# Mask added by 32x32 products, and work and loads of the adapter sum moved between queues, in a gated cross-attention block with a mixed-adapter layer

## The chip, the cores and the metric

One Trainium2 chip, eight NeuronCores, one program on all of them. Each core has 512 of the 4096 tokens and shares nothing with the others but the memory. The metric is the device time of the slowest core in microseconds (us). Engines are named as in the profile: PE is TensorE (PEld its weight loads), DVE VectorE, ACT ScalarE, POOL GpSimd, SP SyncE.

## The reference, cut to what matters

```python
def ref(x, ctx, mask, Wq, Wkv, Wproj, bproj, W, b, ids, weights, g0, g1):
    q = heads(layernorm(x) @ Wq)               # 16 heads of 32
    k, v = heads(ctx @ Wkv)                    # 128 context rows
    s = where(mask, -max, q @ k.T * 32**-0.5)
    o = softmax1(s) @ v                        # softmax over the row padded with a 0
    x = x + tanh(g0) * (o @ Wproj + bproj)
    Wm = sum_k weights[k] * W[ids[k]]          # 8 of 32 adapters, each 512x512
    bm = sum_k weights[k] * b[ids[k]]
    return x + tanh(g1) * (layernorm(x) @ Wm.T + bm)
```

All is float32. Most products split an operand into a high part of type fp32r and a low part (the rest), and add three products: high by high, low by high, high by low.

## The kernel before, in words

A core has 512 tokens, in four tiles of 128, and works on the 16 heads in four groups of four. For each group g the steps form a chain: the queries of the group (`queries`, L698, PE), their copy to SBUF (`keep_q`, L334, ACT), the mask and the scores in the four PSUM banks `sc` (`masks`, L726, and `scores`, L730, PE), the maximum of each token (`quarter_maxima`, L464, DVE; `turn`, L742, PE; `maxima`, L469, DVE), its subtraction by a product into the same banks (`subtract_maxima`, L746, PE), the exponentials in two halves, A and B, of two heads each (`exponentials`, L351, ACT), and then the mask and scores of group g + 1 into the banks that have come free. The numerators and sums of a group (L753, L771, PE) are divided on DVE (`invert_sums`, `divide`). Then come the projection in 48 products (`project`, L789), the second layer norm, the transposes and the products with the mixed adapter (`adapt_0`, `adapt`), and the stores.

The mask is data, since 0 and 1 become 0 and -1e38: a 128x512 tile in bf16, made once by POOL (L246) from bytes that come with the constants, and added to each head's bank by a product with a 128x128 unit matrix (L728). That product is the first into its bank, so it also clears it. A group has four such products: two heads after exponentials A, two after B.

The order of each engine's work is written out by hand, one list for each engine, and each engine goes through its list in order. An instruction that waits for a semaphore holds everything behind it.

- SP's queue of loads (L211 to L217): x in two parts, `first` (context, the keys' and queries' weights of group 0), `second`, `third`, the bias of the projection, `wp_sb` (its weights), `wv_sb` (the values' weights). ACT loads the constants, `small`.
- POOL's queue: the reciprocal deviations, then `load_adapter(k)` (L226), an indirect DMA of one adapter of 128 x 2048 float32 (1.05 MB). Adapters 0, 1 and the adapters' bias and 2 are issued as soon as `second` has landed and the indices are there, then the projection's bias is scaled (L263), and adapter k is issued when adapter k - 3 has landed (L265 to L267). Behind them stand `add_scaled` (L273), `low_outputs` (L269, the low part of the attention's output, which the projection's third products need) and two DMAs that add adapter 7 to the sum (L287).
- ACT scales adapters 0, 3 and 5 whole (`scale_adapter`, L338), 7 in halves and half of 6; DVE adds 1, 2 and 4 to adapter 0 in halves of 1024 columns (`add_adapter`, L496). POOL adds 5 and half of 6 to adapter 3.
- The high parts of `wp_sb` are made by ACT (`high_projection`, L378), the first half in front of `keep_q(1)` and the exponentials of group 0 (L386), the second at L393; the low parts by DVE (`low_projection`, L579), at L584 and L592.

In ACT's list `scale_adapter(0)` (L396) stands in front of `keep_q(2)` and the exponentials of group 1. In DVE's list the adapter halves (1, both) and (2, first) stand ahead of `quarter_maxima(2)` (L596), and (2, second) and (4, both) and `invert_sums(0)` ahead of `quarter_maxima(3)` (L602).

## Time and profile before

| | us |
|---|---|
| median of the three runs shown | 84.05 (84.01 to 91.5) |
| the profiled execution's own time | 84.08 |
| its span, core 2, the slowest | 82.2 |
| spans of the other cores | 80.6 to 81.8 |

| engine, core 2 | busy us | share of the span | instructions |
|---|---|---|---|
| PE | 74.5 | 91% | 398 |
| PEld | 48.4 | 59% | 400 |
| DVE | 64.2 | 78% | 106 |
| ACT | 39.4 | 48% | 55 |
| POOL | 35.9 | 44% | 41 |

The span is the time from a core's first instruction to its last; the profiled execution's own time is 1.9 us longer than the longest span. All times inside the trace count from the core's first instruction. In a row of the timeline the first number is the start, the second the duration of the group of instructions, x the count, and the bracket says how long the engine had been idle before and what ended that.

### The profile page before, as it was taken

How to read it: one execution, taken by the hardware profiler on the slowest of the kernel's cores; microseconds unless marked ns; L12 is line 12 of the kernel's file. 1: busy time of each engine (PE TensorE's matmuls, PEld its weight loads, DVE VectorE, ACT ScalarE, POOL GpSimd, SP SyncE). 2: the span in 40 equal slices, each digit the busy share in tenths (PEclk: the TensorE clock that was granted, in tenths of full speed). 3: DMA queues.
4: the chain of work that ended last, by engine and by line, in shares of the span. 5: the costliest groups of instructions: out<-in, count | busy, mean ns of one | idle time of the engine just before them, and what ended most of it. 6: DMA issues, size and time to landing. Idle time of an engine off the chain costs nothing.

```text
span 82.2 us, 1116 instructions; the slowest of 8 cores (80.6 to 82.2 us)
## 1 busy us (share of the span) xinstructions
PE 74.5 (91%) x398; PEld 48.4 (59%) x400; DVE 64.2 (78%) x106; ACT 39.4 (48%) x55; POOL 35.9 (44%) x41
## 2 busy tenths in 40 slices
PE   2999889979998999999999699999999997999960
PEld 2777559937775586556423111488688444867850
DVE  2008995829799779997999799999879998976640
ACT  4100774760299585509766519950800955062000
POOL 2007850187500136544440696998190000399700
PEclk9999999999999999999999999999999999999999
DMA  0899999999999999979999950069900000000651
GB/s 8 205 237 301 283 291 303 313 333 379 319 319 331 322 344 303 327 291 343 279 299 295 363 203 4 0 126 193 191 0 0 0 0 0 0 8 0 255 191 64
DMA packets 3493, 16.49 MB, mean 201 GB/s; under 512 B 408, under 2 KB 792, under 8 KB 2080
## 3 DMA queue, kind: packets, MB, share of 16 engines
q0 software_dynamic: 1472, 9.45, 38.0%
q1 hardware_dynamic: 1872, 6.82, 25.9%
q10 hardware_dynamic: 144, 0.15, 0.9%
q8 instruction: 3, 0.05, 0.3%
q14 instruction: 2, 0.02, 0.1%
HBM read 14.32 MB, written 1.05 MB: 187 GB/s over the span
## 4 chain that ended last, share of the span: by engine, by line
PE 42%; DMA 21%; DVE 14%; ACT 5%; issue 5%; SPq 5%; POOL 3%; POOLq 1%; DVEq 0%
DMA wp_sb<-in_wproj 21%; PE sc L802 7%; PE b L802 6%; PE b L711 5%; PE sc L941 4%; PE b L721 4%; PE b L929 3%; POOL x_sb L297 3%; DVE adapter L504 3%; DVE quarter_max L466 3%; PE sc L738 3%; ACT probs L354 2%; PE sc L728 2%; DVE shift_row L475 2%; DVE lo L518 1%
## 5 line engine op out<-in xcount | busy, mean ns | idle before, releaser
L229 POOL DMA_INDIRECT adapter<-in_ffn_w,w_index x8 | 10.2, 1270 | 18.2 <-DMA adapter<-in_ffn_w,w_index 13.2
L466 DVE TRANSPOSE_TENSOR_REDUCE quarter_max<-sc 128x64 f32<-128x2048 f32 x4 | 9.2, 2298 | 2.0 <-PE sc L738 2.0
L277 POOL TENSOR_TENSOR adapter<-adapter 128x1024 f32<-128x1024 f32 x3 | 7.1, 2379 | 6.0 <-ACT adapter L340 3.9
L297 POOL TENSOR_TENSOR x_sb<-x_sb,bias_f 128x512 f32<-128x512 f32 x4 | 5.1, 1289 | 9.4 <-DVE lo L518 9.4
L815 PE MATMUL b<-shift_row 128*128 128x512 f32 x22 | 7.8, 532 | 1.4 <-DVE shift_row L547 1.4
L340 ACT ACTIVATE adapter<-adapter,mix 128x2048 f32<-128x2048 f32 x3 | 6.0, 2007 | 5.1 <-DMA adapter<-in_ffn_w,w_index 5.1
L815 PEld LDWEIGHTS b<-shift_row 128*128 128x128 f32 x22 | 5.9, 273 | 3.0 <-DVE shift_row L547 1.4
L354 ACT ACTIVATE probs<-sc 128x1024 f32<-128x1024 f32 x6 | 5.8, 1026 | 3.5 <-PE sc L749 3.5
L504 DVE SCALAR_TENSOR_TENSOR adapter<-adapter,mix 128x1024 f32<-128x1024 f32 x6 | 7.3, 1272 | 0.0
L447 DVE BATCH_NORM_STATS2 bn<-x_sb 128x6 f32<-128x512 f32 x4 | 2.7, 686 | 4.8 <-DMA x_sb<-in_x 4.8
L738 PE MATMUL sc<-q_sb,k_sb 32*128 32x512 f32 x32 | 4.6, 640 | 0.5 <-issue 0.5
L728 PE MATMUL sc<-mask_bf,eye_bf 128*128 128x512 bf16 x14 | 4.2, 380 | 0.6 <-ACT probs L354 0.4
L271 POOL TENSOR_TENSOR o_lo<-o_sb,o_hi 128x512 fp32r<-128x512 f32 x3 | 4.1, 1484 | 1.0 <-ACT o_hi L384 1.0
L721 PE MATMUL b<-wv_sb,first_sb 128*128 128x256 f32 x16 | 4.3, 392 | 0.0
L380 ACT CAST wp_hi<-wp_sb 128x1024 fp32r<-128x1024 f32 x2 | 2.1, 1048 | 4.0 <-DMA wp_sb<-in_wproj 4.0
L384 ACT CAST o_hi<-o_sb 128x512 fp32r<-128x512 f32 x4 | 2.5, 618 | 2.9 <-DVE o_sb L493 2.9
L941 PE MATMUL sc<-adapter,probs 128*128 128x512 f32 x8 | 3.7, 602 | 0.0
L721 PEld LDWEIGHTS b<-wv_sb,first_sb 128*128 128x128 f32 x16 | 2.9, 189 | 1.4 <-issue 1.0
L711 PE MATMUL b<-hi 128*128 128x512 f32 x12 | 3.7, 427 | 0.0
L455 DVE TENSOR_TENSOR lo<-b,hi 128x512 fp32r<-128x512 f32 x4 | 2.8, 690 | 1.1 <-ACT hi L328 1.1
L711 PE MATMUL b<-hi,lo 128*128 128x512 f32 x12 | 3.6, 407 | 0.0
L711 PE MATMUL b<-lo,hi 128*128 128x512 f32 x12 | 3.5, 398 | 0.0
(136 smaller groups left out, 178.4 us busy)
## 6 DMA issues: line engine op xcount, KB each, us to landing
x_sb<-in_x SPq DMA_DIRECT2D x2, 512.0 KB, 6.3
second_sb<-in_second SPq DMA_DIRECT2D x1, 1024.0 KB, 12.9
wp_sb<-in_wproj SPq DMA_DIRECT2D x1, 1024.0 KB, 17.4
wv_sb<-in_wv SPq DMA_DIRECT2D x1, 1024.0 KB, 22.6
adapter<-adapter POOLq DMA_DIRECT2D x2, 512.0 KB, 5.5
first_sb<-in_first SPq DMA_DIRECT2D x1, 768.0 KB, 10.1
out<-x_sb SPq DMA_DIRECT2D x3, 256.0 KB, 2.3
third_sb<-in_third SPq DMA_DIRECT2D x1, 512.0 KB, 13.8
```

The costliest lines, as they stand in the source:

```text
L229: nc.gpsimd.indirect_dma_start(out=adapter[k], out_offset=None, in_=ffn_w, in_offset=bass.IndirectOffsetOnAxis(ap=w_index[:, k:k + 1], axi ...
L277: nc.gpsimd.tensor_tensor(adapter[3][:, columns_of(i)], adapter[3][:, columns_of(i)], adapter[k][:, columns_of(i)], ALU.add).then_inc(pool ...
L297: nc.gpsimd.tensor_tensor(x_sb[:, t, :], x_sb[:, t, :], bias_f[:], ALU.add).then_inc(x1b_ready, 1)
L354: nc.scalar.activation(PROBS[g][:, heads, :], sc[:, heads, :], ACT.Exp, scale=SCALE).then_inc(exp_ready, 1)
L466: nc.vector.tensor_reduce(quarter_max[:, :, 0:TB], sc[:].rearrange("p h (b i) -> p h b i", i=BLOCK), AX.X, ALU.max, apply_transpose=True). ...
L504: nc.vector.scalar_tensor_tensor(out=adapter[0][:, part], in0=adapter[k][:, part], scalar=mix[:, k:k + 1], in1=adapter[0][:, part], op0=AL ...
L711: last = mm(b4[:], (WQ_LO if product == 2 else WQ_HI)[g][:, k, :], (xt_lo if product == 1 else xt_hi)[:, k, :], start=(step == 0), stop=(s ...
L721: last = mm(b7[:, half(i)], ctx_t[:, k, :], wv_sb[:, k, half(i)], start=(k == 0 and i == 0), stop=(k == KB - 1), skip_group_check=True)
L738: last = mm(sc[:, j, :], k_sb[rows(j), g, :], q_sb[rows(j), g % 2, :], start=False, stop=True, skip_group_check=True)
L802: last = mm(PROJ_BANK[t], (o_lo if product == 2 else o_hi)[:, g, tile(t)], (wp_lo if product == 1 else wp_hi)[:, g, :], start=(g == 0 and ...
L815: mm(b4[:], zeros[:, 0:P], zeros, start=True, stop=True)
L941: last = mm(FFN_BANK[0], probs[1][:, 0, k * P:k * P + P], four(adapter[0])[:, k, :], start=(k == 0), stop=(k == KB - 1))
```

## The change

1. The mask comes as an input of its own, `masks`, of bytes, 128 x 4 x 512 (256 KB), loaded by SP between `first` and `second`; the constants lose their 64 KB of it. Copy j is the mask turned by 32 j rows. POOL makes `mask_bf` of it in two instructions of 1024 columns, behind the reciprocal deviations.
2. A group's mask is added by 16 products of 32x32 weights with 512 columns (`add_masks`), all of them behind exponentials B. Those of group 0 stand directly in front of `scores(0)`, no longer between the first transposes.
3. POOL scales the projection's bias first and then waits for `wp_in` (all of `wp_sb`), not for `second_in`; behind that wait stand the loads of adapters 0, 1, the bias rows and 2. Then POOL makes half of the low part of `wp_sb`, issues adapters 3 to 5, adds half of adapter 2, and issues 6 and 7.
4. ACT makes both high halves of `wp_sb` behind `keep_k(3)`. It scales adapter 0, the second half of adapter 2, and 4 and 5, which both stand behind the exponentials of group 2; 3 is no longer scaled by ACT. DVE adds 1 (both halves), 2 (first half) and 3 (both), and has one `low_projection` instead of two. Adapter 4 takes the part of 3 as the place of POOL's sum.

The parts of the diff that matter:

```diff
@@ -210,6 +213,7 @@
             for i in range(2):
                 sp.dma_start(x_sb[:, 2 * i:2 * i + 2, :], x_v[:, i, :, :]).then_inc(x_in[i], 16)
             sp.dma_start(first_sb[:], first).then_inc(first_in, 16)
+            sp.dma_start(mask_u8[:], masks).then_inc(masks_in, 16)
             sp.dma_start(second_sb[:], second).then_inc(second_in, 16)
             sp.dma_start(third_sb[:], third).then_inc(third_in, 16)
             sp.dma_start(bias_p[:], bproj.partition_broadcast(P)).then_inc(bias_in, 16)
...
@@ -243,12 +247,19 @@
             nc.gpsimd.memset(quarter_max[:], 0.0).then_inc(blank_ready, 1)
             pool.wait_ge(half_ready, 1)
             pool.wait_ge(small_in, 16)
-            nc.gpsimd.tensor_scalar(mask_bf[:], mask_u8, MASKED, 0.0, ALU.mult, ALU.add).then_inc(mask_ready, 1)
             nc.gpsimd.tensor_scalar(eye_bf[:], eye, 1.0, 0.0, ALU.mult, ALU.add).then_inc(eye_ready, 1)
             for t in range(T):
                 invert_deviation(t)
+            pool.wait_ge(masks_in, 16)
+            for i in range(2):
+                nc.gpsimd.tensor_scalar(mask_bf[:, 2 * i:2 * i + 2, :], mask_u8[:, 2 * i:2 * i + 2, :], MASKED, 0.0,
+                                        ALU.mult, ALU.add).then_inc(mask_ready, 1)
             pool.wait_ge(index_ready, 1)
-            pool.wait_ge(second_in, 16)
+
+            pool.wait_ge(bias_in, 16)
+            pool.wait_ge(tanh_ready, 1)
+            nc.gpsimd.tensor_scalar(bias_p[:], bias_p[:], tanh_g[:, 0:1], 0.0, ALU.mult, ALU.add).then_inc(bias_p_ready, 1)
+            pool.wait_ge(wp_in, 16)
             load_adapter(0)
             load_adapter(1)
             nc.gpsimd.indirect_dma_start(
...
@@ -258,11 +269,20 @@
             load_adapter(2)
-            pool.wait_ge(bias_in, 16)
-            pool.wait_ge(tanh_ready, 1)
-            nc.gpsimd.tensor_scalar(bias_p[:], bias_p[:], tanh_g[:, 0:1], 0.0, ALU.mult, ALU.add).then_inc(bias_p_ready, 1)
-
-            for k in range(3, NK):
+            pool.wait_ge(wp_hi_ready, 2)
+            nc.gpsimd.tensor_tensor(wp_lo[:, 2:4, :], wp_sb[:, 2:4, :], wp_hi[:, 2:4, :].bitcast(F32), ALU.subtract).then_inc(wp_lo_ready, 1)
+            pool.wait_ge(w_in[0], 16)
+            load_adapter(3)
+            pool.wait_ge(w_in[1], 16)
+            load_adapter(4)
+            pool.wait_ge(w_in[2], 16)
+            load_adapter(5)
+
+            pool.wait_ge(scaled, 2)
+            pool.wait_ge(mixed, 2)
+            nc.gpsimd.tensor_tensor(adapter[0][:, columns_of(1)], adapter[0][:, columns_of(1)], adapter[2][:, columns_of(1)],
+                                    ALU.add).then_inc(half_2_ready, 1)
+            for k in range(6, NK):
                 pool.wait_ge(w_in[k - 3], 16)
                 load_adapter(k)
...
@@ -271,10 +291,10 @@
                 nc.gpsimd.tensor_tensor(o_lo[:, g, :], o_sb[:, g, :], o_hi[:, g, :].bitcast(F32), ALU.subtract).then_inc(o_lo_ready, 1)
             def add_scaled(k, i):
-                pool.wait_ge(scaled, 3 if k == 5 else 6 + i)
+                pool.wait_ge(scaled, 4 if k == 5 else 7 + i)
                 if k == 6:
                     pool.wait_ge(pool_mixed, 1 + i)
-                nc.gpsimd.tensor_tensor(adapter[3][:, columns_of(i)], adapter[3][:, columns_of(i)],
+                nc.gpsimd.tensor_tensor(adapter[4][:, columns_of(i)], adapter[4][:, columns_of(i)],
                                         adapter[k][:, columns_of(i)], ALU.add).then_inc(pool_mixed, 1)
...
@@ -282,8 +302,8 @@
             add_scaled(5, 1)
             low_outputs(0)
             for i in range(2):
-                pool.wait_ge(scaled, 4 + i)
-                pool.wait_ge(mixed, 5 + i)
+                pool.wait_ge(scaled, 5 + i)
+                pool.wait_ge(mixed, 4 + i)
                 nc.gpsimd.dma_start(adapter[0][:, columns_of(i)], adapter[7][:, columns_of(i)],
                                     accum_op=ALU.add).then_inc(last_in[i], 16)
             low_outputs(1)
...
@@ -371,8 +396,8 @@
             keep_xt(2)
             keep_xt(3)
             keep_q0(0)
+            keep_q0(1)
             high_queries(second_sb[:, 3 * KB * P:4 * KB * P], (1,), second_in)
-            keep_q0(1)
             high_queries(third_sb[:], (2, 3), third_in)
             def high_projection(i):
...
@@ -383,13 +408,13 @@
                 act.wait_ge(o_ready, g + 1)
                 nc.scalar.copy(o_hi[:, g, :], o_sb[:, g, :]).then_inc(o_hi_ready, 1)
-            high_projection(0)
             keep_q(1)
             keep_k(1)
             exponentials(0, A)
             exponentials(0, B)
             keep_k(2)
             keep_k(3)
+            high_projection(0)
             high_projection(1)
             padding(0)
             act.wait_ge(mix_ready, 1)
...
@@ -398,24 +423,20 @@
             exponentials(1, A)
             exponentials(1, B)
             padding(1)
-            scale_adapter(3)
+            scale_half(2, 1)
             act.wait_ge(v_mm, 1)
             nc.scalar.activation(v_sb[:], b7[:], ACT.Copy, scale=tanh_g[:, 0:1]).then_inc(v_ready, 1)
             keep_q(3)
             exponentials(2, A)
             exponentials(2, B)
             padding(2)
+            scale_adapter(4)
             scale_adapter(5)
             act.wait_ge(bias_mm, 1)
             nc.scalar.copy(bias_f[:], b4[:]).then_inc(bias_f_ready, 1)
             exponentials(3, A)
             exponentials(3, B)
             padding(3)
-
-            def scale_half(k, i):
-                act.wait_ge(w_in[k], 16)
-                nc.scalar.activation(adapter[k][:, columns_of(i)], adapter[k][:, columns_of(i)], ACT.Copy,
-                                     scale=mix[:, k:k + 1]).then_inc(scaled, 1)
             high_outputs(0)
             scale_half(7, 0)
...
@@ -496,11 +517,12 @@
             def add_adapter(k, i):
                 part = columns_of(i)
                 dve.wait_ge(w_in[k], 16)
-                n = (1, 2, 4).index(k)
-                if n:
-                    dve.wait_ge(mixed, 2 * n - 1 + i)
+                if k == 1:
+                    dve.wait_ge(scaled, 1)
+                elif k == 2 or i == 0:
+                    dve.wait_ge(mixed, 1 if k == 2 else 3)
                 else:
-                    dve.wait_ge(scaled, 1)
+                    dve.wait_ge(half_2_ready, 1)
                 nc.vector.scalar_tensor_tensor(out=adapter[0][:, part], in0=adapter[k][:, part], scalar=mix[:, k:k + 1],
                                                in1=adapter[0][:, part], op0=ALU.mult, op1=ALU.add).then_inc(mixed, 1)
...
@@ -589,15 +610,14 @@
                 nc.vector.tensor_tensor(x_sb[:, t, :], x_sb[:, t, :], bias_p[:], ALU.add).then_inc(res_ready, 1)
             quarter_maxima(1)
             maxima(1)
-            low_projection(1)
+            low_projection(0)
             add_adapter(1, 0)
             add_adapter(1, 1)
-            add_adapter(2, 0)
             quarter_maxima(2)
             maxima(2)
-            add_adapter(2, 1)
-            add_adapter(4, 0)
-            add_adapter(4, 1)
+            add_adapter(2, 0)
+            add_adapter(3, 0)
+            add_adapter(3, 1)
             invert_sums(0)
             quarter_maxima(3)
             maxima(3)
...
@@ -723,9 +743,13 @@
                 if k == KB - 1 and 1 in halves:
                     last.then_inc(v_mm, 1)
-            def masks(heads):
-                for j in heads:
-                    mm(sc[:, j, :], eye_bf[:], mask_bf[:], start=True, stop=False, skip_group_check=True)
+            def add_masks():
+
+                for j in range(HG):
+                    for r in range(P // BLOCK):
+                        q = (r + j) % (P // BLOCK)
+                        mm(sc[quadrant(q), j, :], eye_bf[quadrant(r), quadrant(r)], mask_bf[quadrant(r), j, :], start=True, stop=False,
+                           skip_group_check=True)
             def scores(g):
                 if g == 0:
...
@@ -832,6 +852,9 @@
             transpose_x(3)
             queries_0(0, (1, 2))
             queries_0(1, (0, 2, 1))
+            pe.wait_ge(eye_ready, 1)
+            pe.wait_ge(mask_ready, 2)
+            add_masks()
             scores(0)
             queries(1, range(10))
...
@@ -842,11 +865,9 @@
             subtract_maxima(0)
             keys(2)
             keys(3, (0, 1))
-            pe.wait_ge(exp_ready, 1)
-            masks((0, 1))
             keys(3, (2, 3))
             pe.wait_ge(exp_ready, 2)
-            masks((2, 3))
+            add_masks()
             scores(1)
             queries(2, range(11))
...
@@ -1004,13 +1021,13 @@
     cores = []
     for c in range(CORES):
         b, rows = c // per, slice(c % per * tok, (c % per + 1) * tok)
-        own = small.copy()
         by_tile = mask[b, rows].reshape(2, P, 2, P).transpose(3, 0, 2, 1).reshape(P, tok)
-        own[:, MASK:SMALL] = np.ascontiguousarray(by_tile.astype(np.uint8)).view(np.float32)
+
+        turned = np.stack([np.roll(by_tile.astype(np.uint8), -D * j, axis=0) for j in range(HG)], 1)
         here = rows_over_partitions(context[b].T).reshape(P, KB * P)
         cores.append({'x': np.ascontiguousarray(x[b, rows]),
-                      'first': np.concatenate([here, group(wkv, 0), group(wq, 0)], 1), 'small': own, **shared})
+                      'first': np.concatenate([here, group(wkv, 0), group(wq, 0)], 1), 'small': small, 'masks': turned, **shared})
     nc = bacc.Bacc("TRN2", target_bir_lowering=False, num_devices=CORES)
     args = [nc.dram_tensor(f"in_{name}", a.shape, mybir.dt.from_np(a.dtype), kind="ExternalInput").ap()
...
```

## Rows read from the trace of the kernel before

**Rows 1.** Spans and granted clock of the cores, the two slowest.

```profile
core 1: 81.8 us, clock 0.999
core 2: 82.2 us, clock 0.998
```

**Rows 2.** The page, core 2: what the DMA engines moved, in 40 slices of 2.06 us.

```profile
GB/s 8 205 237 301 283 291 303 313 333 379 319 319 331 322 344 303 327 291 343 279 299 295 363 203 4 0 126 193 191 0 0 0 0 0 0 8 0 255 191 64
```

**Rows 3.** Chain of the work that ended last: start, duration, what.

```profile
4.72 17.40 DMA wp_sb<-in_wproj
...
22.14 1.05 ACT wp_hi L380
23.19 0.48 ACT q_sb L336
```

**Rows 4.** Timeline of ACT.

```profile
23.73 1.95 ACT L354 ACTIVATE probs<-sc 128x1024 f32<-128x1024 f32 x2
...
28.26 2.01 ACT L340 ACTIVATE adapter<-adapter,mix 128x2048 f32<-128x2048 f32 x1 [1.03 <-DMA adapter<-in_ffn_w,w_index]
...
31.95 1.94 ACT L354 ACTIVATE probs<-sc 128x1024 f32<-128x1024 f32 x2 [0.85 <-PE sc L749]
...
43.80 2.00 ACT L340 ACTIVATE adapter<-adapter,mix 128x2048 f32<-128x2048 f32 x1 [1.30 <-DMA adapter<-in_ffn_w,w_index]
...
48.94 1.94 ACT L354 ACTIVATE probs<-sc 128x1024 f32<-128x1024 f32 x2 [2.66 <-PE sc L749]
```

**Rows 5.** Timeline of PE.

```profile
17.17 1.14 PE L738 MATMUL sc<-q_sb,k_sb 32*128 32x512 f32 x8 [0.46 <-issue]
...
22.46 0.51 PE L749 MATMUL sc<-shift_row,ones 32*128 32x512 f32 x4
...
25.73 0.60 PE L728 MATMUL sc<-mask_bf,eye_bf 128*128 128x512 bf16 x2
26.27 1.14 PE L738 MATMUL sc<-q_sb,k_sb 32*128 32x512 f32 x8
...
31.39 0.51 PE L749 MATMUL sc<-shift_row,ones 32*128 32x512 f32 x4
...
34.62 1.14 PE L738 MATMUL sc<-q_sb,k_sb 32*128 32x512 f32 x8
...
56.33 0.62 PE L802 MATMUL sc<-wp_hi,o_lo 128*128 128x512 f32 x2
```

**Rows 6.** Timeline of DVE.

```profile
32.48 3.67 DVE L504 SCALAR_TENSOR_TENSOR adapter<-adapter,mix 128x1024 f32<-128x1024 f32 x3
36.07 2.31 DVE L466 TRANSPOSE_TENSOR_REDUCE quarter_max<-sc 128x64 f32<-128x2048 f32 x1
...
44.59 2.25 DVE L466 TRANSPOSE_TENSOR_REDUCE quarter_max<-sc 128x64 f32<-128x2048 f32 x1
```

**Rows 7.** Timeline of POOL.

```profile
6.66 0.62 POOL L246 TENSOR_SCALAR mask_bf<-consts 128x512 bf16<-128x512 uint8 x1 [5.56 <-DMA consts<-in_small]
...
16.11 1.23 POOL L229 DMA_INDIRECT adapter<-in_ffn_w,w_index  x1 [4.44 <-DVE w_index L566]
...
31.60 1.78 POOL L229 DMA_INDIRECT adapter<-in_ffn_w,w_index  x1 [2.19 <-DMA adapter<-in_ffn_w,w_index]
...
45.89 4.69 POOL L277 TENSOR_TENSOR adapter<-adapter 128x1024 f32<-128x1024 f32 x2 [3.93 <-ACT adapter L340]
...
52.84 1.89 POOL L287 DMA_DIRECT2D adapter<-adapter  x2
54.48 2.83 POOL L271 TENSOR_TENSOR o_lo<-o_sb,o_hi 128x512 fp32r<-128x512 f32 x2
```

**Rows 8.** The page's DMA issues: count, KB, us from issue to landing.

```profile
first_sb<-in_first SPq DMA_DIRECT2D x1, 768.0 KB, 10.1
```

**Rows 9.** DMA queue of POOL, 20.5 to 21 us: packets, MB, share of 16 engines.

```profile
q0 software_dynamic: 4, 0.03, 22.9%
```

**Rows 10.** Engines' busy time, 35 to 36 us; at the end clock, DMA share, GB/s.

```profile
35.00:36.00 1.00, 1.00 (x9) 0.30 (x2) 1.00 (x1) 0.00 (x0) 0.77 (x1) 1.00 0.63 229
```

39 lines of the change are left out of this document (18 added, 21 removed).

## The prediction, made before the change was run

> **What bounds the kernel now.** The first view is that of the cores: core 2 has the longest span, 82.2 us, core 1 comes next with 81.8, at full granted clock [rows 1]. The profiled execution took 84.08 us, so 1.9 us lie around the span, and it stands 0.03 above the median of the runs shown; sums are made in core 2's span and 1.9 us added at the end. Second, the page's slices: from 4 us to 47 the DMA engines move some 0.3 MB per us without a gap, and then next to nothing [rows 2]. That stream carries the loads of SP first and the eight adapters last. Third, the chain: it goes 17.4 us through the load of `wp_sb`, which ACT waits for; then come the high half of `wp_sb` (1.05 us) and the copies of q and k, and only then the exponentials of group 0 [rows 3]. Fourth, the timelines. The subtraction of the maxima begins at 22.46 in group 0 and at 31.39 in group 1 [rows 5], the exponentials at 23.73 and 31.95 [rows 4]: 0.56 us behind where nothing holds them, 1.27 in group 0. So the place of `high_projection(0)` costs 0.7 us on core 2. From the subtraction in group 1 to the scores of group 2 it is 3.23 us [rows 5]; the exponentials end 2.50 after it [rows 4], so the rest is PE's filling and mask products. Last, DVE: the maximum of group 2 begins at 36.07, 1.45 after its scores begin, right behind three adapter halves of 3.67 us in sum [rows 6].
>
> **The mask products.** Before, two products of 128x512 start 0.54 us ahead of the scores behind them [rows 5], so four take 0.86 us of two times 0.43 and a change of tile shape costs 0.1. Half of it stands behind exponentials B. The trace has no 32x32 product. Four products of 32 rows with 512 columns run side by side: the group of four occupies 0.51 us, little more than one of them alone could. The bounds are 0.22 us (16 side by side, as one product of 512 columns) and 3.4 (16 one after another at 0.21). I take 0.45, as the four-tile row is the nearest thing. All of it stands behind exponentials B now, so a group's scores begin at 2.50 + 0.1 + 0.45 = 3.05 us from the subtraction, not 3.23: a gain of 0.2 for each of three groups. In group 0 the products fall into the 0.46 us in which PE waits for the copy of q before the first scores [rows 5], so they cost nothing there while `mask_bf` is ready by 16.7. Its 2048 columns take four times 0.62 = 2.5 us at most [rows 7] from the landing of the bytes, which are ordered right behind `first`: that lands 10.1 us from its issue [rows 8], SP's third, some 1.7 us into the span, so near 12, and the bytes about 0.8 later. That gives 15 to 15.5. If that cover went, each us later would be a us at the start.
>
> The Trainium skill (TensorEngine Tiling (Array Packing), Key Properties) says that a change of the tiling mode drains TensorE; the new order has one more change per group. By the 0.1 us of the row that is 0.3 in sum and is inside the 0.45. The trace agrees that such a change isn't free.
>
> **The moved high parts.** `high_projection(0)` goes behind `keep_k(3)`: 0.7 us come back in group 0. Its 1.05 us and that of the second half then stand from about 25.3 to 27.4, where ACT waited for adapter 0 for 1.03 us up to 28.26 [rows 4]. If adapter 0 landed at the same time the second of them would be late by nothing.
>
> **DVE.** In front of group 2's maximum stand one low half and two adapter halves now, not one and three: 1.2 us less, of which 0.25 were on the path (1.45 against the scores' own 1.14 and a hand-over of 0.06). In front of group 3's maximum it is three halves and the sums as before, right up to 44.59 [rows 6]; DVE was the bound there and stays it. The attention by itself would so come to 0.7 + 0.2 + 0.2 + 0.25 = 1.35 us sooner at group 2, call it 1.2, as group 3's share is lost on DVE. Core 1 had no wait of that kind and would gain 0.7.
>
> **The adapter stream.** This is what speaks against it. In the kernel before, adapter 0 is issued at 16.11 [rows 7] and its first packets move in the half microsecond from 20.5 (4 packets of queue 0) [rows 9]: 4.5 us from issue to first packet, all of it beside SP's loads. Adapter 4 is issued at 31.60, when adapter 2 and most of 3 are through, and in 35 to 36 us the DMA engines are busy for 0.63 of the time [rows 7, 10]: they wait for it for some 4 us, so this delay is there with idle engines too. The other end is the direct DMA at 52.84 [rows 7], the slices show traffic again from 53.4 on [rows 2]: at most 1.5 us. I take 3.9 for an indirect load, by adapter 4.
>
> After the change adapter 0 is issued when `wp_sb` has landed. That was at 22.1 [rows 3]; the masks bring 192 KB more (0.2 MB at 0.33 MB per us, 0.6 us), and the queue is now undisturbed from 20.8 on (0.5 us given back): 22.1 again. By then most of `wv_sb`, the last of SP's loads, has moved too: the slices sum to 5.45 MB at 20.6 us [rows 2], of 5.9 MB for all of SP's loads, so the engines run dry at 23 and wait till 26.0. That is a hole of 3 us in a stream that had none. Adapter 0 lands at 26.0 + 3.2 (1.05 MB at 0.33) + 0.7 for the slowest engine = 29.9, not 28.2; adapter 1 at 33.7, not 31.5; adapter 5 at about 45.9, not 43.8 (each 3.1 to 3.2 behind the one before).
>
> Who waits for it: ACT scales adapter 0 (2.0 us) ahead of q's copy and group 1's exponentials: 29.9 + 2.0 + 0.5 = 32.4, where they began at 31.95 and could begin at 31.2. The scores of group 2 then begin at 32.4 + 1.94 + 0.1 + 0.45 = 34.9 (34.62 before) and its maximum at 36.1. DVE adds adapter 1 from 33.7 to 36.15: 36.1 to 36.2 as well, against 36.07. The gain of the attention is gone, and it is as long as before. Behind that, ACT scales adapter 5 from 45.9 to 47.9; group 3's exponentials (48.94 before) still have room. POOL adds adapter 5 behind it: 4.69 us to 52.6 (50.6 before), then the first low part of the output 1.3 to 53.9, the two DMAs 1.9 to 55.6, and the second low part to 57.0 us (55.8 before). PE took that one at 56.33 [rows 7, 5]. So the projection is 0.7 us late, and from there on to the stores nothing has slack. Two things of POOL come on top: half of `wp_sb`'s low part and half of adapter 2, 2.4 us each by the adds of rows 7. They stand in its waits for adapters 0 and 2; if that cover were gone, the next load would go out up to 1 us later, with two adapters still in the queue.
>
> The sum for core 2 is 82.2 + 0.7 = 82.9. Core 1 I take as the same, since its waits too would hang on the landing of `wp_sb`. With 1.9 around it that is 84.8; `first` should land 0.1 to 0.2 us earlier behind smaller constants, so I say 84.7.
>
> **The rivals.** (a) The loads start soon. Nothing is late if the first packets come within some 1.5 to 2 us of the issue, as at the direct DMA [rows 2, 7]: adapter 0 then lands at 27.7, group 1's exponentials begin at 31.2, and the end moves up by 1.0 to 1.2: 83.0. For it: the 4.5 us at adapter 0 were measured beside full queues. Against it: the idle engines that wait for adapter 4 [rows 10]. The Trainium skill (DMA: Bandwidth & Descriptors, Latency and other measured facts) gives about 1 us to the first byte for a DMA of GpSimd, and by that the result would be this one; the trace shows 4.5 for adapter 0.
>
> (b) Slower, by adapter 1 alone: DVE's two halves of it stand in front of group 2's maximum. Up to a landing at 33.7 that costs nothing, from there each us is a us for all that follows. Loads that take 5 us to start, and engines that finish apart by 2 us as they do now (adapter 1 landed at 31.5, some 3 us behind the bytes of two adapters from 20.8 on), put it at 35.3: 1.6 us, 86.0 with what POOL adds. For it: the landings now trail the bytes. Against it: fresh queues have no backlog.
>
> (c) The mask products don't run side by side. At four rounds of 0.22 plus shape changes, 1.0 us, the group is 0.5 longer than I take it, three times: 1.5 on top where the exponentials set the pace, but part of it lies beside the late adapters, so 85.3. For it: 16 weight loads stand between them. Against it: the four-tile row.
>
> **How the numbers follow.** My case, stream late by 2 to 3 us with attention's gain spent on it: 0.58, its own range 84.0 to 85.5. Rival (a) 0.24, (b) 0.11, (c) 0.07. The range is 82.8 to 86.0: below it lies what (a) has with an early start too, above it the worse part of (b). A change of 2% (82.4 and 85.7) is about what a measurement of this kernel can tell from none. Faster by more: 0.10, a third of (a) and a little of the rest. Slower by more: 0.12, most of (b) and of (c) a part. Within: 0.78.
>
> **What would show it.** Right: exponentials of group 0 begin 0.56 us behind the subtraction and are not held by `wp_sb`; the mask products of a group take 0.4 to 0.5 us; the DMA slices show a hole of 2 to 4 us between 23 and 27; adapter 0 lands near 30 and ACT waits for it ahead of group 1's exponentials; POOL's second low part holds the projection. Wrong: adapter 0 lands by 28.3, or there is no hole in the slices; then it is (a). DVE waiting for adapter 1 beyond 34 is (b); mask products over 0.8 us are (c).

## The result and the profile after

The changed kernel takes 88.94 us (median of four runs, 88.40 to 89.42), the kernel before on the same chip 84.03: a ratio of 1.060, 95% interval 1.050 to 1.070. The prediction said 84.7 with a range of 82.8 to 86.0; it was wrong by 4.2 us. The profiled execution took 89.42, and its longest span, core 6, is 87.2 us.

A ratio and its interval leave out the executions in which one die's cores were over 1% longer than the other's at a lower clock, or that took over 1.5% more than the kernel's fastest, and so a ratio isn't the quotient of the medians; in the set of z1 to z4 below four of the eight cores ran at a lower clock in every execution, those of the kernel before too, so only the other four, 0 to 3, are compared there, and one execution of a2 (91.26 us, also with four such cores) is left out of its count.

The view of the cores, changed kernel:

```profile
core 2: 82.9 us, clock 0.976
...
core 4: 86.5 us, clock 0.940
core 5: 86.5 us, clock 0.957
core 6: 87.2 us, clock 0.978
core 7: 87.2 us, clock 0.979
```

Before, the clock was 0.998 at least [rows 1]. Now no core has it whole; each loses it in the middle, at some point between 45 and 50 us. From the page of core 6, its 40 slices (2.18 us each), TensorE's granted clock and what the DMA engines moved:

```profile
PEclk9999999999999999999999859999999999999999
...
GB/s 4 154 285 300 305 336 291 325 357 308 184 263 237 304 263 315 293 304 327 338 357 331 372 124 4 0 128 205 154 2 0 0 0 0 0 0 0 240 180 60
```

Slices 11 to 13 (22 to 28 us) are the hole of the stream, where [rows 2] had none: 184, 263, 237. In the slices at 48 to 52 us the clock falls. By stretches of 2 us (busy time of PE, PEld, DVE, ACT, POOL; clock, DMA share, GB/s):

```profile
46.00:48.00 2.00, 0.33 (x1) 0.14 (x1) 1.54 (x3) 1.21 (x1) 0.00 (x0) 1.00 0.90 324
48.00:50.00 2.00, 0.59 (x4) 0.23 (x8) 1.97 (x5) 1.26 (x2) 1.13 (x1) 0.83 1.00 352
50.00:52.00 2.00, 2.00 (x12) 0.29 (x5) 1.86 (x5) 0.00 (x0) 2.00 (x2) 0.50 0.46 188
52.00:54.00 2.00, 2.00 (x20) 0.36 (x16) 0.40 (x1) 1.87 (x3) 1.54 (x1) 0.81 0.01 4
```

TensorE works 0.9 us of the 4 from 46 to 50, and then goes on at 0.50, the lower of its two levels, 1.2 GHz. The timeline of PE says what it waited for:

```profile
22.13 0.51 PE L773 MATMUL sc<-shift_row,ones 32*128 32x512 f32 x4
...
24.67 0.44 PE L751 MATMUL sc<-mask_bf,eye_bf 32*32 32x512 bf16 x16
25.04 1.14 PE L762 MATMUL sc<-q_sb,k_sb 32*128 32x512 f32 x8
...
41.83 1.14 PE L762 MATMUL sc<-q_sb,k_sb 32*128 32x512 f32 x8
...
46.93 0.33 PE L768 MATMUL b<-consts,quarter_max 128*128 128x128 f32 x1 [1.30 <-DVE quarter_max L487]
49.41 1.94 PE L791 MATMUL b<-probs,v_sb 128*32 128x512 f32 x8 [2.15 <-ACT bias_f L436]
51.27 0.80 PE L773 MATMUL sc<-shift_row,ones 32*128 32x512 f32 x4
...
55.97 0.50 PE L826 MATMUL sc<-wp_hi,o_hi 128*128 128x512 f32 x1
...
64.42 0.50 PE L826 MATMUL sc<-wp_hi,o_lo 128*128 128x512 f32 x1 [1.77 <-DVE o_lo L637]
```

And ACT's:

```profile
22.68 1.94 ACT L379 ACTIVATE probs<-sc 128x1024 f32<-128x1024 f32 x2 [0.18 <-PE sc L773]
...
28.97 2.00 ACT L360 ACTIVATE adapter<-adapter,mix 128x2048 f32<-128x2048 f32 x1 [2.02 <-DMA adapter<-in_ffn_w,w_index]
...
31.34 1.94 ACT L379 ACTIVATE probs<-sc 128x1024 f32<-128x1024 f32 x2
...
46.79 2.00 ACT L360 ACTIVATE adapter<-adapter,mix 128x2048 f32<-128x2048 f32 x1 [1.18 <-DMA adapter<-in_ffn_w,w_index]
48.69 0.57 ACT L436 COPY bias_f<-b 128x512 f32<-128x512 f32 x1
52.13 1.94 ACT L379 ACTIVATE probs<-sc 128x1024 f32<-128x1024 f32 x2 [2.87 <-PE sc L773]
```

DVE's and POOL's:

```profile
38.90 4.66 DVE L526 SCALAR_TENSOR_TENSOR adapter<-adapter,mix 128x1024 f32<-128x1024 f32 x3
...
44.62 2.25 DVE L487 TRANSPOSE_TENSOR_REDUCE quarter_max<-sc 128x64 f32<-128x2048 f32 x1
...
59.57 2.02 DVE L633 SCALAR_TENSOR_TENSOR adapter<-adapter,mix 128x1024 f32<-128x1024 f32 x1
61.52 2.85 DVE L637 TENSOR_TENSOR o_lo<-o_sb,o_hi 128x512 fp32r<-128x512 f32 x1
```

```profile
37.50 2.39 POOL L283 TENSOR_TENSOR adapter<-adapter 128x1024 f32<-128x1024 f32 x1
...
57.66 2.84 POOL L291 TENSOR_TENSOR o_lo<-o_sb,o_hi 128x512 fp32r<-128x512 f32 x2
61.45 2.37 POOL L297 TENSOR_TENSOR adapter<-adapter 128x1024 f32<-128x1024 f32 x1 [0.94 <-ACT adapter L364]
```

Read these against core 2 of before, whose rows of PE at the same places are these, and the 5.0 us come out:

```profile
43.18 1.14 PE L738 MATMUL sc<-q_sb,k_sb 32*128 32x512 f32 x8
...
46.90 0.33 PE L744 MATMUL b<-consts,quarter_max 128*128 128x128 f32 x1 [0.75 <-DVE quarter_max L466]
47.16 1.06 PE L767 MATMUL b<-probs,v_sb 128*32 128x512 f32 x8
48.38 0.51 PE L749 MATMUL sc<-shift_row,ones 32*128 32x512 f32 x4 [0.16 <-DVE shift_row L475]
...
52.79 0.50 PE L802 MATMUL sc<-wp_hi,o_hi 128*128 128x512 f32 x1
```

And of DVE and POOL there:

```profile
39.91 3.63 DVE L504 SCALAR_TENSOR_TENSOR adapter<-adapter,mix 128x1024 f32<-128x1024 f32 x3
...
58.70 0.68 DVE L617 TENSOR_TENSOR o_lo<-o_sb,o_hi 128x512 fp32r<-128x512 f32 x1
```

```profile
59.37 2.41 POOL L277 TENSOR_TENSOR adapter<-adapter 128x1024 f32<-128x1024 f32 x1 [2.06 <-ACT adapter L417]
```

- Scores of group 3 begin at 41.83, not 43.18: the attention is 1.35 us ahead (core 2 of before began its first scores at 17.17, core 6 at 16.82, so 0.35 of it is the start). But DVE's last maximum begins at 44.62, before at 44.59 [rows 6]: DVE began the three adapter halves in front of it 1.0 us sooner (38.90 for 39.91), but they took 4.66 us, not 3.63, beside POOL's new half of adapter 2 (37.50 to 39.89). All the gain ends here; turn(3) is at 46.93, before at 46.90.
- `numerators(1)` (L791) then waits 2.15 us for the copy `bias_f`, since its bank is the one that the copy empties. The copy stands in ACT's list behind the scaling of adapter 4 and 5, and ACT waited for 5 until 46.79.
- The numerators take 1.94 us, not 1.06, and the subtraction 0.80, not 0.51: the lower clock. The subtraction of group 3 stands behind the numerators: 51.27, before 48.38, so +2.9. The projection begins at 55.97, before at 52.79: +3.2. Of that 2.25 is the later start of the numerators (49.41 for 47.16), and the remaining 0.93 is what the lower clock takes up to there.
- DVE's last low part takes 2.85 us where POOL adds beside it, and PE waits 1.77 us: +1.8. Sum 5.0.

Only cores 6 and 7 pay the last item. On cores 0, 3, 4 and 5 the low part took 0.68 or 0.69, but the projection began at 56.6 to 57.4. All eight pay the copy: the numerators begin 1.5 to 2.9 us behind turn(3), before 0.26. The lower clock takes more on those four than on core 6: from the numerators to the projection it is 7.3 to 7.9 us, before 5.6. And on cores 0, 3, 5 and 7 ACT's wait for adapter 0, until 29.0 to 30.6, is on the path: groups 1 and 2 are 9.4 to 10.0 us apart, before 8.3 to 8.6.

### The profile page after: what moved, and what is told of

Same layout as the page of the kernel before. It is cut to its first block, busy times and chain, and to the rows that moved or that the text cites. A ratio compares the mean times of both kernels' runs of the same rounds, so it can differ in the third digit from the quotient of the medians.

```text
span 87.2 us, 1216 instructions; the slowest of 8 cores (82.9 to 87.2 us)
## 1 busy us (share of the span) xinstructions
PE 73.8 (85%) x448; PEld 47.3 (54%) x448; DVE 66.1 (76%) x104; ACT 40.2 (46%) x56; POOL 43.1 (49%) x44
## 4 chain that ended last, share of the span: by engine, by line
DMA 41%; PE 19%; DVE 12%; issue 8%; POOL 6%; SPq 5%; ACT 4%; POOLq 1%; DVEq 0%
DMA adapter<-in_ffn_w,w_index 22%; DMA wp_sb<-in_wproj 19%; PE sc L958 4%; PE b L826 4%; PE b L791 4%; POOL adapter L233 4%; DVE o_lo L637 3%; PE b L946 3%; POOL x_sb L317 3%; ACT adapter L360 2%; DVE inv_rows L511 2%; DVE lo L540 1%; PE sc L826 1%; DVE x_sb L644 1%; SPq L216 1%
## 5 line engine op out<-in xcount | busy, mean ns | idle before, releaser
L839 PE MATMUL b<-shift_row 128*128 128x512 f32 x22 | 6.9, 482 | 1.4 <-DVE shift_row L569 1.4
L839 PEld LDWEIGHTS b<-shift_row 128*128 128x128 f32 x22 | 5.2, 244 | 2.7 <-DVE shift_row L569 1.4
L364 ACT ACTIVATE adapter<-adapter,mix 128x1024 f32<-128x1024 f32 x4 | 4.5, 1150 | 2.9 <-DMA adapter<-in_ffn_w,w_index 2.9
L791 PE MATMUL b<-probs,v_sb 128*32 128x512 f32 x16 | 3.0, 825 | 2.1 <-ACT bias_f L436 2.1
L826 PE MATMUL sc<-wp_hi,o_lo 128*128 128x512 f32 x8 | 3.1, 406 | 1.8 <-DVE o_lo L637 1.8
L451 ACT COPY probs<-b 128x512 f32<-128x512 f32 x1 | 0.6, 587 | 7.5 <-PE b L676 7.5
L806 PE MATMUL b<-probs,ones 128*32 128x512 f32 x24 | 3.2, 599 | 0.7 <-DVE z_x L505 0.7
L356 ACT COPY q_sb<-b 128x512 f32<-128x512 f32 x3 | 1.7, 578 | 4.1 <-PE b L731 4.1
```

The source lines that it names most:

```text
L791: last = mm(O_BANK[g][rows(j), :], v_sb[:, at:at + D], PROBS[g][:, j, :], start=True, stop=True, skip_group_check=True)
L826: last = mm(PROJ_BANK[t], (o_lo if product == 2 else o_hi)[:, g, tile(t)], (wp_lo if product == 1 else wp_hi)[:, g, :], start=(g == 0 and ...
L839: mm(b4[:], zeros[:, 0:P], zeros, start=True, stop=True)
```

## The experiments

Time is the median of the runs of the kernel, with the median of before in the same set; "fell" counts the core-executions whose mean granted clock was below 0.985. The mean says that a core fell, not where. The kernel before had 2 of 224 in the sets of the x, y, a and b runs, and 0 of 28 on cores 0 to 3 in the set of z1 to z4, where "fell" counts these cores only and the times are those of all cores. A ratio stands where its interval could be formed.

| run | us | before | ratio, 95% | fell |
|---|---|---|---|---|
| changed kernel | 88.94 | 84.03 | 1.060 (1.050 to 1.070) | 31 of 32 |
| x1 loads early | 87.19 | 83.80 | | 28 of 32 |
| x2 before, loads late | 86.80 | 83.80 | 1.033 (1.023 to 1.042) | 4 of 32 |
| x3 bias copy earlier | 89.12 | 83.80 | 1.066 (1.059 to 1.073) | 22 of 32 |
| x4 before, new masks | 86.36 | 83.80 | | 14 of 40 |
| y1 x1 + x3 + filler | 87.27 | 84.68 | | 5 of 32 |
| y2 x1 + x3 | 87.83 | 84.68 | 1.046 (1.032 to 1.061) | 19 of 48 |
| y3 x4 + filler | 86.00 | 84.68 | 1.018 (1.005 to 1.032) | 6 of 32 |
| y4 changed + filler | 92.32 | 84.68 | | 18 of 40 |
| z1 changed, old masks | 88.73 | 86.19 | | 14 of 20 |
| z2 nothing late | 87.19 | 86.19 | | 2 of 24 |
| z3 before, high part moved | 90.19 | 86.19 | | 17 of 24 |
| z4 changed, POOL waits | 88.82 | 86.19 | | 15 of 16 |
| a1 z1 + x3 | 88.98 | 83.89 | 1.060 (1.053 to 1.067) | 23 of 48 |
| a2 high and low part moved | 85.02 | 83.89 | 1.011 (1.004 to 1.018) | 0 of 24 |
| a3 z2 again | 85.05 | 83.89 | 1.013 (1.008 to 1.019) | 4 of 40 |
| a4 before, bias copy held | 87.19 | 83.89 | 1.021 (1.014 to 1.029) | 17 of 40 |
| b1 best of parts | 84.97 | 84.42 | 1.004 (0.997 to 1.011) | 1 of 32 |
| b2 a1 + POOL waits | 86.85 | 84.42 | 1.026 (1.017 to 1.035) | 9 of 32 |

The theory at the start: the late stream is passed on to `numerators(1)` by the bias copy, the granted clock falls, and DVE is held by POOL. The rival: one of these alone is the loss.

**Loads (x1, x2).** x1 puts the loads back behind `second`; x2 puts them behind `wp_in` in the kernel before.

```diff
-            pool.wait_ge(wp_in, 16)
+            pool.wait_ge(second_in, 16)
             load_adapter(0)
```

> The changed kernel, but adapters 0, 1 and 2 are issued as soon as second has landed, as before the change, and POOL scales the projection's bias behind them. Theory 1 (the late stream alone is the loss: adapter 5 lands at 46.8, so the copy bias_f, behind the scaling of adapter 5 in ACT's list, holds numerators(1) and TensorE stands still long enough to lose its clock): adapter 5 lands by 44, the wait of numerators(1) is under 0.5 us, the granted clock stays at its full level, and the time is 83.0 to 84.0, at or below the kernel before. Theory 2 (the work moved to POOL and the two whole adapters in a row on ACT are the loss): bias_f is still late and the time stays at 87 or above.

> The kernel before, with one part of the change: POOL scales the projection's bias first and waits for wp_sb to land before it issues adapters 0, 1 and 2. Theory 1: adapter 5 lands near 46.5 to 47, bias_f is ready near 49, TensorE waits 2 us in front of numerators(1), the clock falls, and the time is 87 to 89.5. Theory 2: the late loads cost no more than the 1 us that the prediction gave them, 84.5 to 85.2, and the clock stays full.

x1 is 3.4 us above before, not 4.9, and the cores that keep their clock have 79.8 and 80.5 us; the others still lose it. So the loads are a part, not the whole, and theory 1 missed: as the second had it, with the loads early `numerators(1)` still waits 0.6 to 1.6 us for the copy on six cores, as adapter 5 is there at 44.2 to 44.8 on five of them (43.80 before [rows 4]) and PE gets there sooner. x2 loses 3.3% with nearly every clock whole, between its theories' ranges. Its way is another one, since the order of before has the scaling of 3, not a half of 2, in front of the copies of q; ACT's timeline, core 3, has all of group 3's queries behind a load:

```profile
40.02 2.00 ACT L339 ACTIVATE adapter<-adapter,mix 128x2048 f32<-128x2048 f32 x1 [6.12 <-DMA adapter<-in_ffn_w,w_index]
```

**The bias copy (x3, a4).** x3 is the changed kernel with the copy between the scalings of 4 and 5. a4 is the kernel before with four copies of 128x512 into a spare tile in front of it:

```diff
             scale_adapter(5)
+            for n in range(4):
+                nc.scalar.copy(spare[:, n, :], bias_p[:])
             act.wait_ge(bias_mm, 1)
             nc.scalar.copy(bias_f[:], b4[:]).then_inc(bias_f_ready, 1)
```

> The changed kernel, but ACT copies bias_f ahead of the scaling of adapter 5 instead of behind it; the loads stay late. Theory 1: numerators(1) no longer waits for adapter 5, bias_f is ready near 46.2, the granted clock stays full; what is left is the wait of group 1's exponentials for adapter 0 and POOL's chain behind adapter 5, so 84.7 to 86.0. Theory 2: nothing that matters has moved, 88 to 89.5.

> The kernel before; ACT makes four copies of 128x512 into a spare tile (2.0 to 2.2 us) ahead of the bias copy, nothing else. numerators(1) should wait 1.1 to 1.5 us for it. Theory (idle time there takes the clock): the granted clock falls in a third or more of the cores, right behind that wait, numerators take 1.9 instead of 1.06, and the time is 86.5 to 88.5. Rival (a wait costs only itself): the clock stays full and the time is before plus 1.2 to 1.5 us.

x3 takes that wait to nothing and is not faster, as its second theory had it: in its profile the scores of groups 1 and 2 are up to 11.0 us apart (core 6; 8.4 before), since ACT waits for adapter 0 between them, and the clock falls there too on cores 0 and 6 (near 36 us); DVE's half of adapter 6 (L633) took 6.06 us beside POOL on core 4. a4 shows what the wait does by itself: 17 of 40 fell, none of 56 before. Its median is 3.3 us above before, but its ratio, 2.1%, rests on two executions (85.49 and 85.96), in which three cores and two fell. Those lie above the rival's 85.1 to 85.4 and below the theory's 86.5; the other three, 87.2 to 87.7, are in the theory's range. PE's timeline, core 1, then core 3:

```profile
49.11 1.06 PE L771 MATMUL b<-probs,v_sb 128*32 128x512 f32 x8 [0.68 <-ACT bias_f L414]
```

```profile
48.90 1.93 PE L771 MATMUL b<-probs,v_sb 128*32 128x512 f32 x8 [2.49 <-ACT bias_f L414]
```

In that execution waits of 0.0 to 0.8 us (cores 0, 1, 2, 5, 6) left the clock whole, waits of 1.3 to 2.5 (cores 3, 4, 7) took it. A third or more of the cores, as the theory had it.

**The clock and the masks (x4, y1 to y4, z1, a1).** x4 is the kernel before with the mask part alone. The fillers are products into a free bank, 128x256, in front of turn(3), where PE waits for DVE: ten of them, eight in y3.

```diff
             sums(1, ALL)
+            fill(10)
             turn(3)
             numerators(1)
```

> The kernel before with the first part of the change alone: the mask as an input of its own, made bf16 by POOL behind the deviations, added by 16 products of 32x32 tiles behind exponentials B. Theory 1: 16 products take 0.35 us to the scores, so each group's scores come 0.2 us sooner, less what 0.2 MB more in the load stream costs: 83.4 to 84.2. A rival of its own, that more weight loads and changes of shape cost more than they save: 84.8 or more.

> The kernel before with the 16 mask products alone, and eight products of 128x128 weights with 256 columns in front of turn(3), where it has no work. Theory 3: no core falls, 83.2 to 84.0, as the kernel before or a little below. Else: 85.5 to 87 as without them.

> The same without the ten products. Theory 3: some cores fall to the half level for 3.4 us or more near 45 to 50 us, others don't; cores that don't have spans of 79.5 to 80.8, the slowest 83 to 84.5, the time 84.5 to 86.5. The theory that the late copy bias_f alone takes the clock: no core falls, 82.0 to 83.2.

> The changed kernel with the loads issued early, as in the first run, and bias_f copied ahead of the scaling of adapter 5, and ten products of 128x128 weights with 256 columns (1.07 us at 0.107 each, results used by nobody) where TensorE waits 1.3 us for group 3's maximum, in front of turn(3). Theory 3 (the mask products are so short that TensorE does too little between 40 and 47 us, and the granted clock falls to its half level there in some cores of each execution): the clock stays at its full level in all cores and the time is 82.0 to 83.2, below the kernel before. If the clock isn't what was lost, it is as the run without the ten products.

The masks alone cost the clock in 14 of 40, where the kernel before beside them had none of 56. In x4 the wait in front of turn(3) is 0.96 to 1.30 us, before 0.65 to 0.76: PE arrives sooner, DVE doesn't. Fillers there took the falls from 14 of 40 to 6 of 32 (x4, y3) and from 19 of 48 to 5 of 32 (y2, y1). The first pair, on two chips, could be chance; the second ran side by side. So what PE does in that gap matters; the fillers do nothing else. But y1, y2 and y3 are all slower than their theory had them: y1's four runs went from 84.37 to 88.23, for 82.0 to 83.2, and in the one of 86.67 the two longest cores (83.9 and 84.0) had the clock whole: it is not all.

The gap is not the only place either. In the profiles of x4, y2 and y4 one core each (6, 2, 0) loses the clock near 12 us, before any scores. There the change has taken work from TensorE: the masks of group 0 stood between the first transposes, and now it waits there for x and `first`. PE, x4's core 6, then core 2 of before:

```profile
11.69 1.74 PE L680 MATMUL b<-first_sb 128*128 128x128 f32 x8 [0.71 <-DMA first_sb<-in_first]
```

```profile
11.82 1.16 PE L673 MATMUL b<-first_sb 128*128 128x128 f32 x8 [0.35 <-DMA first_sb<-in_first]
```

From there to the first scores core 6 takes 6.96 us, core 2 of before 5.35. No run puts work into that place, so what it is worth is not shown.

> The changed kernel with its late loads and its late bias_f as they are, and TensorE kept at work: ten such products in front of turn(3), and nine with 512 columns of zeros, added to a bank of the scores, between turn(3) and numerators(1), where it waits for bias_f. What is left of the loss is the late stream by itself. If the clock is half of the loss: 85.5 to 87.0 with a full clock. If the late stream is all of it: 88.5 and above.

y4, the changed kernel with ten fillers in front of turn(3) and nine products that add zero in front of `numerators(1)`, took 92.32, more than the changed kernel itself. That lies in the range of its second reading, 88.5 and above, but the fillers can cost time of their own, so it doesn't tell the two apart. In its profile `turn(3)` waits for nothing, but the subtraction of group 3 begins at 47.3 to 52.7, and DVE's low part took 2.85 us on all eight cores. Four of its cores fell there, three of them far from the gap (near 12, 37 and 62 us).

z1 and a1 are the changed kernel with the old masks; a1 has the copy earlier too.

> The changed kernel with the mask part alone undone: mask from the constants, four products of 128x512 in two halves, as before; loads behind wp, bias copy behind the scalings of 4 and 5, split work kept. Theory (late stream and bias copy cost some 3 to 4%, the short mask products lose the clock and cost 1.5 to 2.5 us more): 86.5 to 87.3 us, the granted clock full in nearly all cores (at most 3 of 32 core-executions fall), numerators(1) still waits 1 to 2 us for the bias copy in the cores whose adapter 5 lands past 46. Rival (the clock falls because TensorE waits long for the late bias copy, not because of the mask products): the clock falls here too, in 8 or more of 32, and the time stays at 88 to 89.5.

> The changed kernel with the old mask and the bias copy between the scalings of adapters 4 and 5; loads still behind wp. If TensorE's clock falls because of the idle time ahead of numerators(1) (1.0 to 1.2 us with the copy behind both scalings, 0.4 on a core that kept its clock), it stays full here in nearly all cores not disturbed otherwise, and the time is that of the late stream alone, 85.5 to 87, with numerators(1) 0.0 to 0.4 us late. Rival (late loads take the clock by other waits): it falls in a third of the cores or more, 87.5 to 89.

z1 shows that it doesn't take the short mask products: 14 of 20 core-executions fell without them. Core 0 waited 0.43 us for the copy and had a span of 80.7; cores 1 to 3 waited 1.00 to 1.23, fell and had 84.0 to 85.5. a1 shows the same of the copy: with no wait for it on any core of the profile 23 of 48 fell, in the profile behind waits of 0.95 to 1.30 us in front of turn(3), while three cores with 0.95 to 0.99 kept it. Both missed their theory, and their rivals came. What is common is idle TensorE, from whatever cause; most often it is that between the scores and the numerators of group 3, where the kernel before has up to 0.76 us.

**POOL beside DVE (z4, b2).** One edit, to the changed kernel and to a1:

```diff
             low_outputs(2)
+            pool.wait_ge(o_3_lo_ready, 1)
             add_scaled(6, 0)
```

> The changed kernel; POOL waits for DVE's last low part of the output before it adds half of adapter 6. Theory: the low part takes 0.68 us in all cores, none 2.86, and the low part's 2.1 us on the slowest cores go: 87.0 to 88.2. Rival (the delay falls elsewhere, as POOL's add now stands beside DVE's additions in the projection): 88.5 to 89.5.

> a1 (changed kernel, old masks, bias copy early, loads late; 1.060 of before) with one edit: POOL waits for DVE's last low part before it adds half of 6. In a1's profiled run that low part took 2.85 us in two of the cores looked at and PE waited 1.85 us for it. Theory (shared access to memory by POOL's addition): the low part takes 0.68 in all cores and the time falls by 1.5 to 2 us, to a ratio of 1.035 to 1.045. Rival (the delay goes elsewhere): the ratio stays at 1.05 to 1.065.

In both the low part took 0.68 or 0.69 us on all eight cores. In z4 that brought nothing that can be seen: the falls remained, 15 of 16, and cores 0 to 3 had spans of 84.9 us in the mean, in the changed kernel's set 85.0; but these cores had no long low part in the changed kernel's profile either. In b2 it brought 3.4%, from 1.060 to 1.026, more than expected. DVE and POOL of a1, core 6, then of b2, core 7:

```profile
60.24 2.85 DVE L630 TENSOR_TENSOR o_lo<-o_sb,o_hi 128x512 fp32r<-128x512 f32 x1
```

```profile
59.55 2.99 POOL L290 TENSOR_TENSOR adapter<-adapter 128x1024 f32<-128x1024 f32 x1 [0.33 <-ACT adapter L357]
```

```profile
60.42 0.68 DVE L631 TENSOR_TENSOR o_lo<-o_sb,o_hi 128x512 fp32r<-128x512 f32 x1
```

```profile
61.18 2.41 POOL L290 TENSOR_TENSOR adapter<-adapter 128x1024 f32<-128x1024 f32 x1 [1.77 <-DVE o_lo L631]
```

Above, in the changed kernel, POOL's addition ends at 63.82 and DVE's low part at 64.37, 0.55 behind it: DVE stood still until POOL was through. The Trainium skill (SBUF — State Buffer, Who interferes with whom) says that a VectorE instruction with two SBUF inputs and a GpSimd one that reads SBUF share a port, and that whoever issues first has it for the whole instruction; the trace agrees, with 2.85 for 0.68. Back to back, POOL's instructions can hold it longer: in x3 on core 4 DVE's half of adapter 6 begins at 54.95, three of POOL's run without a gap until 59.92, and DVE's ends at 61.01. a1 and b2 ran on two chips, each against the kernel before on its own; that b2 lost the clock less often (9 of 32) is part of its gain.

**The moved high part (z3, a2).** z3 moves `high_projection(0)` behind `keep_k(3)` in the kernel before, a2 also DVE's `low_projection(0)` behind the maxima of group 1.

> The kernel before with one edit: the first high half of wp behind the copy of keys 3. Prediction's step: 0.7 us back in group 0 on cores where wp landed late; exponentials of group 0 start 0.56 us behind the subtraction. Theory: the gain is lost in part on DVE's maxima later: 83.3 to 84.0. Rival (the exponentials of group 1 then wait for adapter 0's scaling, so nothing is gained): 84.0 to 84.5.

> The kernel before with the first high half of wp behind the copy of keys 3 and, unlike the run before this one, DVE's first low half behind the maxima of group 1, so that no maximum waits for it. Prediction's step alone: exponentials of group 0 at 0.56 us behind the subtraction, group 1's subtraction up to 0.7 us earlier on the cores where wp_sb lands late. Theory: as fast as before or 0.3 to 0.7 us faster on the slowest core, since two low halves now stand in front of adapter 1 on DVE. Rival (DVE is then late for group 2 and the gain is lost): within 0.2 us of before or 0.5 slower.

z3 tests little but an oversight of mine: DVE's list has `low_projection(0)` in front of `quarter_maxima(1)`, so the maximum waits for what ACT now does late (3.15 us at 26.50):

```profile
26.50 1.23 DVE L581 TENSOR_TENSOR wp_lo<-wp_sb,wp_hi 128x1024 fp32r<-128x1024 f32 x1 [3.15 <-ACT wp_hi L380]
...
30.06 2.31 DVE L466 TRANSPOSE_TENSOR_REDUCE quarter_max<-sc 128x64 f32<-128x2048 f32 x1
```

In a2 group 1's scores begin 8.58 us behind group 0's on all eight cores; before it was 9.0 and 9.1 on cores 0 and 2 and 8.6 on the others. So the high part held only two of eight cores, by 0.5. And the low half that DVE now makes in front of group 2's maximum costs more: subtraction to subtraction 9.7 us, before 8.5. DVE's timeline, core 5:

```profile
31.05 2.32 DVE L581 TENSOR_TENSOR wp_lo<-wp_sb,wp_hi 128x1024 fp32r<-128x1024 f32 x2
33.28 3.67 DVE L504 SCALAR_TENSOR_TENSOR adapter<-adapter,mix 128x1024 f32<-128x1024 f32 x3
36.87 2.31 DVE L466 TRANSPOSE_TENSOR_REDUCE quarter_max<-sc 128x64 f32<-128x2048 f32 x1
```

Five pieces stand back to back; one low half more (1.18) is 1.1 us more on the path. That is what the change's half for POOL is good for. a2 is 1.1 us slower than before, more than its rival allowed.

**Nothing late (z2, a3, b1).** z2 and a3 are one kernel, run twice: the changed one with loads early, old masks, the copy earlier and POOL's wait. b1 is that with the new masks and ten fillers.

> z1 with the loads early again (behind second, the bias of the projection scaled behind them), the bias copy between the scalings of 4 and 5, and POOL waiting for DVE's last low part before it adds half of 6. What is left of the change: the high halves of wp behind the exponentials, split low part and adapter 2. Theory: nothing late, clock full, no shared-port delay of the low part: 82.3 to 83.7, at or below the kernel before. Rival (POOL's two extra jobs are what costs, since loads 3 to 7 stand behind them in its queue): 84.5 to 86.5, with adapter 5 landing past 45.

> The same kernel as z2_no_late_parts, for an undisturbed comparison: on the cores of the die with a full clock it was as long as the kernel before (81.1 to 82.5 against 80.5 to 83.3). Theory: within 1% of before, clock full. Rival: 1 to 3% slower, because TensorE is close to losing its clock in the middle of it.

> The changed kernel with everything that was found to cost taken out: loads early, the bias copy between the scalings of 4 and 5, ten filler products before turn(3), and POOL waiting for DVE's last low part before it adds half of 6. Its cores with a full clock had spans of 80.1 to 82.3 in y1. Theory: 83.5 to 85.0, no low part longer than 0.7 us, the clock full in nine of ten cores. Hoped for: below the kernel before (83.0 or less). Rival (TensorE is so close to losing its clock that any other delay takes it): 86 to 87.5.

In z2 cores 0 to 3 have spans of 81.6 us in the mean, before 81.4. a3 is 1.3% slower than before, b1 level with it. Neither beats it. b1's attention is faster: from group 0's scores to the projection 34.4 us on five of eight cores, before 35.1 on those that weren't held. It is given back at once, by POOL: adapter 5 is scaled at 45.3, added until 52.1, and the first low part comes behind it (PE's and POOL's timelines, core 4):

```profile
53.40 0.50 PE L831 MATMUL sc<-wp_hi,o_lo 128*128 128x512 f32 x1 [1.22 <-POOL o_lo L291]
```

```profile
47.40 4.72 POOL L297 TENSOR_TENSOR adapter<-adapter 128x1024 f32<-128x1024 f32 x2 [4.26 <-ACT adapter L361]
52.06 1.28 POOL L291 TENSOR_TENSOR o_lo<-o_sb,o_hi 128x512 fp32r<-128x512 f32 x1
```

DVE's half of adapter 6 takes 1.83 to 2.69 us on six of the eight cores there, before 1.27.

The chain of single edits is then: a1 1.060; POOL waits, b2 1.026; loads early, a3 1.013; masks and fillers, b1 1.004. The last step is no larger than the intervals, and the chain begins at a kernel that has the old masks and the early copy already and is as slow as the changed one.

## Why the prediction was wrong

- **Mask products**: right, and better than forecast. Sixteen take 0.43 to 0.44 us and the scores start 0.37 behind them; groups 0 and 1 are 8.22 apart on all eight cores, before 8.57 to 8.63 where nothing held: 0.36 for this group, forecast 0.2. What the group-0 masks did for TensorE at the start, where they stood, was no term.
- **Moved high part**: the mechanism was right, exponentials of group 0 begin 0.55 behind the subtraction. Its size was read from core 2, the slowest, and holds for two cores of eight.
- **Adapter stream**: a hole in the slices, ACT waiting for adapter 0 ahead of group 1's exponentials (31.34): right. First packets came 1.6 to 2.1 us behind the issue (core 6), not 3.9, but the engines then moved 246 to 279 GB/s up to 30 us, not 330, and adapter 0 was there at 28.97, forecast 29.9; on core 5 at 30.56. That it ended near the forecast was two errors against each other. Adapter 5 was there at 46.79, forecast 45.9.
- **DVE**: its last maximum was forecast at the time of before, 44.59, and came at 44.62. That is luck: the forecast had DVE with no more to do there than before, and it began 1.0 sooner and lost as much to POOL.
- **"Behind that, ACT scales adapter 5 from 45.9 to 47.9; group 3's exponentials (48.94 before) still have room"**: this is the step that failed. I looked at the next instruction of the path on ACT and not at the copy of the bias between, nor at who waits for it. With its own numbers the step would have said: copy done at 48.4, `numerators(1)` 1.2 us late on PE, and the subtraction behind it. PE would then have come to POOL's second low part at 57.5, behind its 57.0, so the 1.2 stands in place of the 0.7 and gives 84.7 + 0.5 = 85.2. Measured it was 2.25, as adapter 5 came 0.9 later. With that the sum is about 86.2, just outside the range; the rest of the miss isn't this step's, and x3 and a1, without the wait, are as slow as the changed kernel: the clock and DVE beside POOL, below, were missing too.
- **Work and its clock**: the sum had no term for TensorE losing its clock. In [rows 1] it was whole, and I took that as given, while each gain in front of DVE's maximum made PE's wait at turn(3) longer (0.75 to 1.30). That is 0.93 us on core 6 and 1.7 to 2.3 on cores 0, 3, 4 and 5.
- **POOL's extra jobs**: priced as cover for later loads, 2.4 us each. What the half of adapter 2 cost is DVE's time beside it, 1.0 us at the adapter halves. The 2.2 at the low part come from an old job, POOL's half of adapter 6. Before, it began on all eight cores just as DVE's low part ended (59.37 and 59.38 on core 2). In the changed kernel DVE's own half of 6 took 2.02, not 1.27, beside POOL's late low parts, and the low part fell behind POOL's addition. x4, without any extra job for POOL, shows the same 2.02 and 2.85 on core 5, which had lost its clock.
- **"The projection is 0.7 us late" by POOL's second low part**: not in the changed kernel, where PE came later still; in b1, where PE is on time, POOL's low part holds it by up to 1.2.
- **Rivals**: (c) did not come. Of (b) there was a trace: DVE waited for adapter 1 on all cores, till 34.27 at the latest (core 5), which held the maximum of group 2 by 0.2 us. Core 5 is past the sign's 34, but 0.2 us is not the rival's 1.6. (a) needed the loads to start soon, which they did, and was no help.

So on core 6 the 5.0 us are 2.25 of waiting for the copy, 0.93 of clock and 1.8 of DVE beside POOL. On cores 0, 3, 4 and 5 more clock and, but for core 4, the wait for adapter 0 stand in place of the last. What each is worth by itself in the changed kernel is not shown, since taking one away lets others come. Not settled is why the clock falls on one core and not on the next with the same waits.

## What to carry to other kernels

When a transfer is moved later, follow every instruction of each engine's list that stands behind its waits, small copies too, and for each ask whose bank or tile it frees; the price is read from the engine that waits for that, not from the next big one. A gain in front of a wait that another engine ends is no gain, and a TensorE that idles more there can lose its clock and pay for it behind. Before work is given to GpSimd, look which VectorE instructions with two SBUF inputs can come to stand beside it.
